# Dilated attention in a convolution block: two banks for the weighted values, three buffers of weights, output of two strips

### What does this kernel compute?

```python
def _atrous_attn(q, k, v, num_heads, r):
    qh = q.reshape(B, num_heads, hd, H, W)
    kp = _unfold3(k, r).reshape(B, num_heads, hd, 9, H, W)
    attn = softmax(einsum('bnchw,bnckhw->bnkhw', qh, kp) * scale, axis=2)
    vp = _unfold3(v, r).reshape(B, num_heads, hd, 9, H, W)
    out = einsum('bnkhw,bnckhw->bnchw', attn, vp)
...
t1 = tx + _window_attn(n1, qkv1_w, proj1_w, proj1_b, NUM_HEADS, 1)   # t2, t3: r = 2, 3
cat = concatenate([xc1, t1, t2, t3, pool], axis=1)
tr = relu(bn(conv1x1(cat, tc_trans_w) + tc_trans_b))
tr = tr + mlp(ln(tr))
```

### What does the change do?

The weighted values go by turns to banks 6 and 7, and the turned output lies beside them in the same banks. The weights (`ph`, `pb`) have three buffers and are used one step later, `weigh` stands behind `scores_t`, and `turn_out` stands behind `scores`. `attn` has two buffers. The two halves of a strip's output projection are made in two steps, at steps 6 and 7 of the strip and not both at step 5; one more chunk of keys and values is made ahead of the loop. The scratch for dynamic DMA is set to 2048 bytes.

```diff
-FIRST_CHUNKS = 3
-MADE_AHEAD = 6
+FIRST_CHUNKS = 4
+MADE_AHEAD = 5
-PROJECT_AT = 5
+PROJECT_AT = 6
...
-        taken |= {st.first, st.first + 1} | ({st.first + PROJECT_AT} if st.index else set())
+        taken |= {st.first, st.first + 1} | ({st.first + PROJECT_AT + t for t in range(CT)} if st.index else set())
...
+        pv_out = [bank[6 + i][:, 0:PAIRS * 65] for i in range(2)]
+        turned = [bank[6 + i][:, 320:320 + P] for i in range(2)]
...
             def low_weights(b, n):
                 pool.wait_ge(exp_done, nth(b, n + 1))
-                pool.wait_ge(pv_ready, nth(b, max(n - 1, 0)))
+                pool.wait_ge(pv_ready, nth(b, max(n - 2, 0)))
...
             def weigh(b, n):
-                pe.wait_ge(norm_done, nth(b, n))
+                pe.wait_ge(at_copied, nth(b, max(n - 1, 0)))
...
-                        last = mm(bank[6][:, j * 65:(j + 1) * 65], ph[n % 2][:, s0, j * P:(j + 1) * P], vb[n % NV][:, s1, j, :],
+                        last = mm(pv_out[n % 2][:, j * 65:(j + 1) * 65], ph[n % 3][:, s0, j * P:(j + 1) * P], vb[n % NV][:, s1, j, :],
...
             def turn_out(b, n):
                 pe.wait_ge(norm_done, nth(b, n + 1))
-                pe.wait_ge(at_copied, nth(b, n))
-                nc.tensor.transpose(bank[7][:, 0:P], ...
+                nc.tensor.transpose(turned[n % 2], ...
...
-                for n in range(NB + 5):
+                for n in range(NB + 6):
                     if n < NB:
                         scores(b, BLOCKS[n])
+                    if 0 <= n - 6 < NB:
+                        turn_out(b, n - 6)
                     if 0 <= n - 1 < NB:
                         turn_max(b, n - 1)
                     if n in PROJECT_BY_BLOCK:
-                        for t in range(CT):
-                            make(b, FIND["p", 0, PROJECT_BY_BLOCK[n], t])
-                    if 0 <= n - 4 < NB:
-                        weigh(b, n - 4)
-                    if 0 <= n - 5 < NB:
-                        turn_out(b, n - 5)
+                        make(b, FIND["p", 0, *PROJECT_BY_BLOCK[n]])
                     if 0 <= n - 2 < NB:
                         scores_t(b, BLOCKS[n - 2])
+                    if 0 <= n - 5 < NB:
+                        weigh(b, n - 5)
                     for task in BY_BLOCK.get(n, []):
                         make(b, task)
...
# VectorE, in its step n
-                        for t in range(CT):
-                            add(b, FIND["p", 0, PROJECT_BY_BLOCK[n], t])
-                    if 0 <= n - 4 < NB:
-                        normalise(b, n - 4)
+                        add(b, FIND["p", 0, *PROJECT_BY_BLOCK[n]])
+                    if 0 <= n - 5 < NB:
+                        normalise(b, n - 5)
...
             def exps(b, n):
                 act.wait_ge(st_ready, nth(b, n + 1))
-                act.wait_ge(pv_ready, nth(b, max(n - 1, 0)))
+                act.wait_ge(pv_ready, nth(b, max(n - 2, 0)))
...
# ScalarE, in its step n
-                    if 0 <= n - 5 < NB:
-                        copy_out(b, BLOCKS[n - 5])
+                    if 0 <= n - 6 < NB:
+                        copy_out(b, BLOCKS[n - 6])
...
-    nc = bacc.Bacc("TRN2", target_bir_lowering=False, num_devices=1)
+    nc = bacc.Bacc("TRN2", target_bir_lowering=False, num_devices=1, dynamic_dma_scratch_size=2048)
```

More of the change, by code:

```diff
@@ L163 @@
 BEFORE_N = len(BEFORE)
-PROJECT_BY_BLOCK = {st.first + PROJECT_AT: st.index - 1 for st in STRIPS[1:]}
+PROJECT_BY_BLOCK = {st.first + PROJECT_AT + t: (st.index - 1, t) for st in STRIPS[1:] for t in range(CT)}
 for _n in range(NB):
     if _n in PROJECT_BY_BLOCK:
-        ALL += [Task("p", STRIPS[PROJECT_BY_BLOCK[_n]].r, PROJECT_BY_BLOCK[_n], t) for t in range(CT)]
+        ALL.append(Task("p", STRIPS[PROJECT_BY_BLOCK[_n][0]].r, *PROJECT_BY_BLOCK[_n]))
         BY_BLOCK.setdefault(_n, [])
@@ L265, in build @@
         room = sb("room", [P, 2 * 2 * PAIRS * NBMAX * 2 * NQ // 2])
-        work = sb("work", [P, NV * VROW + 2 * 2 * VROW + 2 * 512 + 2 * 512 + 2 * PAIRS * HD + 2 * CHUNK + 2 * NKB * PAIRS * NK // 2 + CT * NBMAX * NQ])
+        work = sb("work", [P, NV * VROW + 2 * 2 * VROW + 3 * 512 + 3 * 512 + 2 * PAIRS * HD + 2 * 2 * CHUNK + 2 * NKB * PAIRS * NK // 2 + CT * NBMAX * NQ])
         QW = PAIRS * NBMAX * 2 * NQ // 2
@@ L277, in build @@
         o += 2 * 2 * VROW
[L279 to L282, removed]
+        pb = [work[0:NK, o + i * 512:o + (i + 1) * 512] for i in range(3)]
+        o += 3 * 512
+        ph = [work[0:NK, o + i * 512:o + (i + 1) * 512].bitcast(F16).rearrange("p (s n) -> p s n", s=2) for i in range(3)]
+        o += 3 * 512
         an = work[:, o:o + 2 * PAIRS * HD].rearrange("p (i j c) -> p i j c", i=2, j=PAIRS)
         o += 2 * PAIRS * HD
-        attn = work[:, o:o + 2 * CHUNK].rearrange("p (a r w) -> p a r w", a=2, r=CH_ROWS)
-        o += 2 * CHUNK
+        attn = [work[:, o + i * 2 * CHUNK:o + (i + 1) * 2 * CHUNK].rearrange("p (a r w) -> p a r w", a=2, r=CH_ROWS) for i in range(2)]
+        o += 2 * 2 * CHUNK
         KBW = PAIRS * NK // 2
@@ L653, in low_weights @@
                 pool.wait_ge(exp_done, nth(b, n + 1))
-                pool.wait_ge(pv_ready, nth(b, max(n - 1, 0)))
+                pool.wait_ge(pv_ready, nth(b, max(n - 2, 0)))
                 pool.sem_inc(pool_passed, 1)
-                nc.gpsimd.tensor_tensor(ph[n % 2][:, 1], pb[n % 2], ph[n % 2][:, 0], ALU.subtract).then_inc(weights_low, 1)
+                nc.gpsimd.tensor_tensor(ph[n % 3][:, 1], pb[n % 3], ph[n % 3][:, 0], ALU.subtract).then_inc(weights_low, 1)
             KEYS_AHEAD = 5
@@ L825, in turn_out @@
                 pe.wait_ge(norm_done, nth(b, n + 1))
-                pe.wait_ge(at_copied, nth(b, n))
-                nc.tensor.transpose(bank[7][:, 0:P], an[:, n % 2].rearrange("p j c -> p (j c)"), ident).then_inc(at_ready, 1)
+                nc.tensor.transpose(turned[n % 2], an[:, n % 2].rearrange("p j c -> p (j c)"), ident).then_inc(at_ready, 1)
             def make(b, task):
@@ L837, in make @@
                         last = mm(to[:, :], comp_w[:, task.r - 1, hp, task.part * P:(task.part + 1) * P],
-                                  attn[:, hp].rearrange("p r w -> p (r w)"), start=(hp == 0), stop=(hp == 1))
+                                  attn[task.at % 2][:, hp].rearrange("p r w -> p (r w)"), start=(hp == 0), stop=(hp == 1))
                 elif task.kind == "v":
@@ L1150, in normalise @@
             def normalise(b, n):
-                o_ = bank[6][:, 0:PAIRS * 65].rearrange("p (j c) -> p j c", j=PAIRS)
+                o_ = pv_out[n % 2].rearrange("p (j c) -> p j c", j=PAIRS)
                 dve.wait_ge(pv_ready, nth(b, n + 1))
@@ L1337, in exps @@
                 act.wait_ge(st_ready, nth(b, n + 1))
-                act.wait_ge(pv_ready, nth(b, max(n - 1, 0)))
-                fn(ph[n % 2][:, 0], bank[4 + n % 2][0:NK, :], ACT.Exp, scale=HD ** -0.5)
-                fn(pb[n % 2], bank[4 + n % 2][0:NK, :], ACT.Exp, scale=HD ** -0.5).then_inc(exp_done, 1)
+                act.wait_ge(pv_ready, nth(b, max(n - 2, 0)))
+                fn(ph[n % 3][:, 0], bank[4 + n % 2][0:NK, :], ACT.Exp, scale=HD ** -0.5)
+                fn(pb[n % 3], bank[4 + n % 2][0:NK, :], ACT.Exp, scale=HD ** -0.5).then_inc(exp_done, 1)
             def copy_max(b, blk):
@@ L1353, in copy_out @@
                 act.wait_ge(at_ready, nth(b, n + 1))
-                if blk.turn == 0 and st_.index:
+                if blk.turn == 0 and st_.index > 1:
                     for t in range(CT):
-                        task = FIND["p", 0, st_.index - 1, t]
+                        task = FIND["p", 0, st_.index - 2, t]
                         act.wait_ge(made[task.index % 2], bank_count(b, task))
                 a = blk.col + blk.skip * st_.r
-                fn(attn[:, :, :, a:blk.col + (QB - 1) * st_.r + 1:st_.r],
-                   bank[7][:, 0:P].rearrange("p (e y x) -> p e y x", e=2, y=QB)[:, :, :, blk.skip:], ACT.Copy).then_inc(at_copied, 1)
+                fn(attn[st_.index % 2][:, :, :, a:blk.col + (QB - 1) * st_.r + 1:st_.r],
+                   turned[n % 2].rearrange("p (e y x) -> p e y x", e=2, y=QB)[:, :, :, blk.skip:], ACT.Copy).then_inc(at_copied, 1)
             def high_part(b, task):
```

### Where does the old version spend its time?

One profiled execution on the slowest core, in us unless ns is written; L12 is line 12 of the kernel. 1 busy time (PEld: TensorE's weight loads), 2 busy tenths in 40 slices (PEclk: granted clock), 3 DMA queues, 4 the chain that ended last, 5 costly groups with the idle time before them and its releaser, 6 DMA issues.

```text
span 5125.1 us, 113469 instructions
## 1 busy us (share of the span) xinstructions
PE 4209.8 (82%) x35192; PEld 2519.8 (49%) x35192; DVE 3592.9 (70%) x7339; ACT 3025.4 (59%) x5852; POOL 2767.7 (54%) x3621
## 2 busy tenths in 40 slices
PE   3989988699588988879958898877986898887897
PEld 2456666344236666534424666653432466664343
DVE  4567766599657776569955776657994577665898
ACT  0268878455227887745523787874551488786454
POOL 0046768366206676746611666774660266676565
PEclk6999999899799999989979999998997999999898
DMA  3044433000104443310011444330001244432000
GB/s 148 1 91 92 94 84 80 35 25 25 56 13 93 95 92 84 70 38 25 25 47 27 93 92 95 82 85 12 25 25 47 44 91 93 92 83 70 20 25 22
DMA packets 474525, 312.17 MB, mean 61 GB/s; under 512 B 264965, under 2 KB 453377, under 8 KB 470529
## 3 DMA queue, kind: packets, MB, share of 16 engines
q1 hardware_dynamic: 473984, 305.53, 23.8%
HBM read 147.92 MB, written 74.07 MB: 43 GB/s over the span
## 4 chain that ended last, share of the span: by engine, by line
PE 49%; DVE 14%; issue 14%; ACT 13%; POOL 4%; SPq 2%; DMA 2%; DVEq 0%; ACTq 0%; POOLq 0%
PE bank L950 7%; PE bank L963 6%; PE bank L837 6%; PE bank L934 5%; PE bank L852 4%; DVE bank L1268 4%; PE bank L820 3%; ACT keys L1377 3%; ACT work L1340 2%; PE bank L759 2%; DVE keys L1170 2%; ACT work L1339 2%; PE bank L778 2%; PE bank L764 2%; PE bank L774 2%
## 5 line engine op out<-in xcount | busy, mean ns | idle before, releaser
L656 POOL TENSOR_TENSOR work<-work 100x512 f16<-100x512 f32 x836 | 966.0, 1156 | 760.8 <-ACT work L1340 463.4
L1268 DVE SCALAR_TENSOR_TENSOR bank<-keys,dw_w,bank 128x512 f32<-128x512 f32 (+2 forms) x1696 | 1175.3, 704 | 100.5 <-PE bank L950 47.6
L1148 DVE TENSOR_REDUCE mx<-bank 128x4 bf16<-128x400 f32 x836 | 480.4, 575 | 299.3 <-PE bank L793 284.6
L852 PE MATMUL bank<-n,qkv_w 128*128 128x512 f16 x2352 | 581.1, 384 | 68.4 <-DVE n L1142 40.6
L820 PE MATMUL bank<-work 100*128 100x65 f16 x10032 | 447.3, 193 | 227.5 <-DVE work L1158 159.0
L950 PE MATMUL bank<-keys,room 128*128 128x512 f16 (+1 forms) x2304 | 545.8, 383 | 12.5 <-POOL keys L595 12.1
L820 PEld LDWEIGHTS bank<-work 100*128 100x128 f16 x10032 | 381.2, 97 | 343.8 <-issue 278.8
L963 PE MATMUL bank<-room,keys 128*128 128x512 f16 (+2 forms) x1728 | 411.1, 379 | 158.2 <-POOL room L602 151.8
L1339 ACT ACTIVATE work<-bank 100x512 f16<-100x512 f32 x836 | 495.7, 593 | 26.6 <-PE bank L810 18.2
L1158 DVE TENSOR_TENSOR work<-bank,rec 64x128 f32<-64x128 f32 x1672 | 483.1, 289 | 40.4
L1346 ACT ACTIVATE room<-bank 4x512 f16<-4x512 bf16 x836 | 493.4, 590 | 20.2
(11 more groups left out here) (151 smaller groups left out, 7905.3 us busy)
## 6 DMA issues: line engine op xcount, KB each, us to landing
work<-vimg SPq DMA_DIRECT2D x836, 101.6 KB
vimg<-work SPq DMA_DIRECT2D x384, 130.0 KB, 2.6
room<-work SPq DMA_DIRECT2D x512, 64.0 KB, 2.1
room<-work SPq DMA_DIRECT2D x288, 72.0 KB, 2.1
g<-x_dram SPq DMA_DIRECT2D x8, 2048.0 KB, 10.3
room<-work SPq DMA_DIRECT2D x512, 32.0 KB, 2.0
room<-x_dram SPq DMA_DIRECT2D x56, 256.0 KB, 3.0
out_dram<-room SPq DMA_DIRECT2D x56, 256.0 KB, 2.2
```

The source lines that it names most:

```text
L656: nc.gpsimd.tensor_tensor(ph[n % 2][:, 1], pb[n % 2], ph[n % 2][:, 0], ALU.subtract).then_inc(weights_low, 1)
L852: last = mm(to[:, :], qkv_w[:, s0, task.r - 1, k, col:col + P], n1[:, s1, k, y:y + (QB - 1) * r + 1:r, :], start=(m == 0), stop=(m == 5))
L1268: last = v.scalar_tensor_tensor(sums, win, dw_w[:, m, k:k + 1], sums, ALU.mult, ALU.add)
```

### How fast was the old version?

| what | value |
|---|---|
| median of 3 runs | 5125.49 us |
| profiled execution, its own time | 5126.97 us |
| its span in the profile | 5125.1 us |
| TensorE matmul busy | 4209.8 us, 82% |
| VectorE busy | 3592.9 us, 70% |
| ScalarE busy | 3025.4 us, 59% |
| GpSimd busy | 2767.7 us, 54% |
| mean granted TensorE clock | 0.935 |
| blocks' low weights (L656) per 100 us, 300 to 700 us | 30 to 33 |
| the same, 700 to 900 us | 37 to 41 |
| TensorE busy in each 100 us, 300 to 900 us | 83.65 to 90.95 us |

### What happened to the run time?

Slower: a run takes 1.8% more time than it did.

The changed kernel takes 5221.11 us (median of 4 runs, 5207.11 to 5229.23) against 5127.57 us before (4 runs): ratio 1.0179, 95% interval 1.0154 to 1.0203, so 93.5 us slower. The profiled execution of it took 5222.61 us.

What follows compares the result with a forecast made beforehand. The prediction took the dilated attention's steps as bound by a loop through several engines, with TensorE waiting for VectorE's normalisation. +140 - 65 - 25 + 10 = +60 us, shaded to +40, gave 5165 us, range 5060 to 5235.

Steps and rivals of the forecast that it cites:

- steps with a projection of q, k or v stay near 3.05 us: Dilated attention: the turn waits for the same normalisation as the weighing did, so the loop through several engines is not cut.
- about 1.0 us of the normalisation lies bare: Steps without a q, k or v projection behind the weighing: only the scores, about 0.2 us, cover the normalisation.
- the +140: Two output-projection steps a strip, bare wait against 0.39 us today: about 1.4 us more for each of 100 strips.
- -65 us for the low weights' wait: Attention stages: TensorE's 12.9 us wait for low weights between 400 and 900 us, times 5.2, is removed.
- -25 us for the output projection's: Idle before the output projection's matmuls, 60.3 us in the whole run, falls by about 25 us.
- one wait of 7.8 us an image: Before the output projection's matmuls: a wait that seems to come once an image and was expected to stay.
- forecast at +50: Attention loop: the terms +140, -65 and -25 us taken together, without the +10 us for chunks ahead and drain.
- More chunks ahead of the loop and one more drain step: Before and behind the attention loop: about 4 us an image less what the loop is spared, roughly +10 us.
- the shading by -20: Whole sum: +60 us lowered to +40 since other engines catch up in the longer steps.
- The rival of the prediction: Weighing's VectorE waits mostly order; half of them and POOL wait gone: -145 us, 4980 us; chance of faster 0.34.

### Why the kernel became slower, and where the prediction went wrong

The main cause: `turn_out` was moved to the second place in TensorE's step, right behind the scores, and there it waits for the normalisation of the block that was weighed at the end of the step before. TensorE stood 378.7 us ahead of it. With this one call moved behind the weighing, and all else of the change kept, the kernel took 4908.23 us instead of 5221.11. So the rest of the change gains about 220 us over the kernel before (5127.57 us), and the place of the turn costs 313. The two banks alone, put into the kernel before, gained 50 us; how the rest of the 220 divides between the three buffers of weights, the later weighing and the schedule was not run.

The prediction was 5165 us, +40, range 5060 to 5235. The direction came as forecast, at more than twice the size (+93.5).

- Said: steps with a projection of q, k or v stay near 3.05 us, since the turn takes over the weighing's wait and the loop over ScalarE and VectorE has the same length. Held: two such steps took 6.06 us against 6.08; over the run these steps took 2.85 us on average before and after (after: q 2.91, k 3.05, v 2.56).
- Said: where nothing stands behind the weighing, about 1.0 us of the normalisation lies bare; in the two steps a strip with an output projection that makes +140 us. Right in kind, and smaller: two bare waits of 0.72 us in a strip, less the 0.39 us of before, are about 100 us for the 96 strips whose output projection lies in the loop. (Twice 1.0 less 0.39 is 1.6 us and not the 1.4 that the +140 used.) The same wait in steps without any projection had no term: they grew from 1.98 to 2.17 us, +24 us.
- Said: -65 us for the low weights' wait and -25 us for the output projection's, of which one wait of 7.8 us an image would stay. The first was 67.8 us and went, though the turn's wait took its place. The second fell by 58.5 us, from 60.3 to 1.8: the long wait, 7.6 to 8.1 us in each image, went as well.
- The loop was thus forecast at +50. By kinds of steps, at the number of steps each kind has, it became 60 us slower (output projections +37, steps without any +24, k +32, q -10, v -24). That the two are near is in part luck: the bare waits were sized too high, the removed ones too low, and the steps without any projection were left out. In the steps with an output projection, the one with both halves had cost 5.60 us before and the empty one 1.98, together only 0.39 us less than two of 3.98.
- The step that failed: "More chunks ahead of the loop and one more drain step cost about 4 us an image less what the loop is spared, +10 us". Measured: the stretch ahead of the loop grew by 34.2 us, the drain (the steps behind the last scores) by 18.8, and the 16 tasks that left the loop spare it about 13: +40. The four tasks made ahead in each image have nothing to hide behind; a pair of k and v takes 4.2 us there, since its bank waits for the halves on ScalarE and VectorE. The drain grew with the place of the turn, where TensorE waits 0.90 us in each of its steps, and not by its additional step: with the turn behind the weighing and as many steps it took 65.2 us, as in the kernel before.
- Also failed: the shading by -20, "since other engines catch up in the longer steps". Nothing of that showed. The loop's 60 and these 40 make 100; the spans of the two profiles differ by 95.5 us.
- The rival of the prediction, that the waits for VectorE are order and not latency, was true of the parts and not of this arrangement. It had the size too low: with the turn behind the weighing the wait ahead of it was 19 us in all, and the time 221 us under the kernel before.

The stretch ahead of the loop in the changed kernel, by TensorE's timeline:

```profile
265.22 1.47 PE L854 MATMUL bank<-n,qkv_w 128*128 128x512 f16 x6 [1.13 <-DVE keys L1171]
266.53 1.47 PE L845 MATMUL bank<-qkv_w,n 128*128 128x256 f16 x12
...
269.42 1.47 PE L854 MATMUL bank<-n,qkv_w 128*128 128x512 f16 x6 [1.42 <-DVE keys L1171]
...
293.04 0.35 PE L796 MATMUL bank<-work,room 96*128 96x100 f16 x4
```

And its drain, where nothing but scores transposed, weighing and turn is left:

```profile
931.23 0.47 PE L829 MATMUL bank<-matc,work 128*128 128x128 f32 x1 [0.90 <-DVE work L1159]
931.50 0.87 PE L823 MATMUL bank<-work 100*128 100x65 f16 x12
933.27 0.47 PE L829 MATMUL bank<-matc,work 128*128 128x128 f32 x1 [0.90 <-DVE work L1159]
```

What was tested and what only read: the place of the turn, the weighing's place, the schedule and the two banks were each run. Swapping weighing and scores transposed, so that 0.44 us more stand between weighing and turn, gave 5110.00 us: 111 us of the 313, of which 54 in the steps with an output projection, 24 in those without any, 20 with q, 14 in the drain, and none with k or v. Two banks alone in the kernel before gave 5075.64 us. With the old schedule put back (both halves of the output projection in one step, one chunk less ahead) the changed kernel took 5273.85 us, so the tasks ahead of the loop, 34 us by themselves, are more than paid back inside it: about 56 us of waits for a store of values came back with the old schedule. The exact share of the clock in the steps with an output projection was not isolated.

In this trace TensorE's matmuls start in the order written: in the changed kernel the turn starts at 711.89 after its wait, and the matmuls written behind it at 712.06 and 712.11. That agrees with the Trainium skill, "TensorE: Matmul & The Clock Gate", Part 2, "Step-by-step: what each phase is for", by which matmuls stay in program order and only weight loads are pulled ahead.

### What carries over to other kernels?

A second buffer takes one wait away, but the data still go through the same engines: look for the next instruction that waits for the same semaphore, and put it as late in the in-order engine's step as its own reader allows. Count the time from the producer to that instruction over the step boundary; here one call was worth 313 us of 5221. Price what is moved ahead of or behind a loop by its exposed rate there (4.2 us for a pair of k and v), not by what it cost inside the loop.

### What did the runs show of the hardware that was not expected?

Short waits alone, with no long one among them, stood beside a fallen clock, and the next long run of matmuls paid. In the drain of the changed kernel TensorE waited 0.90 us in each step of about 2.04 us and was busy 3.87 of 7.00 us, at a granted clock of 0.50, the lower level of 1.2 GHz. The last output projections began at it: their eight records took 5.67 us against 3.67 at the full 2.4 GHz. From 880 to 912 us, with waits of 0.59 to 0.72 us in nearly every step, the granted clock stayed at 1.00. The loss at the end of an image is not new: in the kernel before the same eight records took 6.37 us in the first image.

```profile
880.00:912.00 32.00, 24.10 (x356) 18.72 (x354) 19.95 (x61) 26.52 (x58) 27.16 (x40) 1.00 0.31 72
...
929.00:936.00 7.00, 3.87 (x40) 2.92 (x40) 2.42 (x10) 1.58 (x5) 1.16 (x1) 0.50 0.00 0
936.00:942.00 6.00, 5.67 (x8) 2.23 (x8) 0.55 (x2) 0.09 (x1) 0.00 (x0) 0.65 0.00 0
```

By the Trainium skill, "TensorE: Matmul & The Clock Gate", Part 1, "What's actually happening", the lower clock is the default state and activity releases it. These rows agree: 1.00 in the busier stretch, 0.50 in the drain.
